# POOL scatters nine expert outputs ahead of the last two sends, and expert numbers come in words of eight, read behind the up passes

**Profile.** How to read it: one execution, slowest core, us unless ns; L and a number is a source line. 1 busy time by engine, 2 the same in 40 slices (tenths; PEclk the granted TensorE clock), 3 DMA queues, 4 the chain that set the end, 5 groups by cost and what they waited for, 6 DMA issues and landing times.

```text
span 347.5 us, 7224 instructions
## 1 busy us (share of the span) xinstructions
PE 269.1 (77%) x1618; PEld 204.0 (59%) x1618; DVE 254.7 (73%) x1037; ACT 201.2 (58%) x533; POOL 178.1 (51%) x173
## 2 busy tenths in 40 slices
PE   4998958989997797987589978899999999930000
PEld 1554645668785465765458757687777778820000
DVE  0557769998849999999836767867776777620794
ACT  2657765575667586757545565455555565520266
POOL 0596850000073754275553047777777777773720
PEclk9999999999999999999857999999999999985555
DMA  7940000000013511011134311134444311113935
GB/s 221 355 140 2 0 1 1 2 0 3 0 45 88 229 33 39 10 48 32 40 94 110 87 49 47 56 116 118 113 113 118 103 41 50 47 48 102 373 101 151
DMA packets 26077, 28.87 MB, mean 83 GB/s; under 512 B 5029, under 2 KB 20647, under 8 KB 25652
## 3 DMA queue, kind: packets, MB, share of 16 engines
q1 hardware_dynamic: 20196, 17.28, 16.8%
q0 software_dynamic: 4848, 10.60, 9.4%
q10 hardware_dynamic: 992, 0.53, 0.6%
HBM read 17.27 MB, written 11.58 MB: 83 GB/s over the span
## 4 chain that ended last, share of the span: by engine, by line
PE 38%; DVE 23%; issue 16%; POOL 10%; ACT 7%; DMA 3%; SPq 1%; DVEq 0%; ACTq 0%; POOLq 0%
PE PS L547 6%; PE PS L527 6%; POOL spare L1319 5%; PE PS L529 4%; PE PS L528 4%; PE PS L454 3%; PE PS L536 3%; POOL spare L1323 3%; DVE pr L896 2%; PE PS L517 2%; POOL expert_out L1359 2%; DVE hh L1128 2%; DVE pr L889 2%; PE PS L441 1%; DMA kT<-expert_out 1%
## 5 line engine op out<-in xcount | busy, mean ns | idle before, releaser
L1346 POOL DMA_INDIRECT buckets<-rows,posi x64 | 64.5, 1008 | 108.3 <-DVE posi L1022 73.6
L1128 DVE TENSOR_TENSOR hh<-PS,sg 128x256 f32<-128x256 f32 x71 | 30.1, 424 | 30.4 <-ACT sg L745 28.4
L745 ACT ACTIVATE sg<-PS 128x256 f32<-128x256 f32 x71 | 27.2, 384 | 41.7 <-PE PS L529 41.2
L547 PE MATMUL PS<-wdn,hT 128*128 x284 | 44.0, 278 | 0.7 <-DVE sil L1147 0.6
L1359 POOL DMA_INDIRECT expert_out<-sil,xg x39 | 38.2, 981 | 11.9 <-issue 9.8
L454 PE MATMUL PS<-vp,pT 128*128 128x128 f32 x288 | 39.2, 282 | 4.2 <-DVE xres L908 3.5
L527 PE MATMUL PS<-spare,xgl 128*128 x71 | 35.7, 503 | 6.3 <-DVE hh L1128 5.4
L429 PE MATMUL PS<-kT,qT 128*128 128x512 f32 (+3 forms) x96 | 36.8, 493 | 3.5 <-ACT kT L636 2.7
L454 PEld LDWEIGHTS PS<-vp,pT 128*128 128x128 f32 x288 | 35.2, 194 | 6.3 <-issue 5.1
L547 PEld LDWEIGHTS PS<-wdn,hT 128*128 128x128 f32 x284 | 37.7, 193 | 1.3 <-issue 1.3
L1359 POOL DMA_INDIRECT expert_out<-pr,ex x32 | 31.5, 983 | 9.8 <-issue 7.0
(11 more groups left out here) (180 smaller groups left out, 630.6 us busy)
## 6 DMA issues: line engine op xcount, KB each, us to landing
xg<-buckets SPq DMA_DIRECT2D x39, 65.5 KB, 2.0
ex<-buckets SPq DMA_DIRECT2D x32, 65.5 KB, 2.0
xres<-in_mu POOLq DMA_DIRECT2D x1, 2048.0 KB, 12.3
wup<-in_wupT SPq DMA_DIRECT2D x1, 2048.0 KB, 8.3
qT<-expert_out SPq DMA_DIRECT2D x8, 256.0 KB, 5.3
kT<-expert_out SPq DMA_DIRECT2D x8, 256.0 KB, 5.8
out<-kT SPq DMA_DIRECT2D x8, 256.0 KB, 2.3
wup<-in_muT SPq DMA_DIRECT2D x1, 1024.0 KB, 9.3
```

What stands on the lines that cost most here:

```text
L547: last = mm(PS[:, 4, 0:D], hT[:, j % 2, k * P:(k + 1) * P], wdn[:, bass.ds(e * HIDDEN + k * D, D)], start=k == 0, stop=k == 1)
L745: ac(sg[:, j % 2, :], PS[:, 1 + j % 2, HIDDEN:2 * HIDDEN], ACT.Silu).then_inc(S_si, 1)
L1128: tt(hh[:, j % 2, :], PS[:, 1 + j % 2, 0:HIDDEN], sg[:, j % 2, :], ALU.mult).then_inc(S_h, 1)
L1346: gp.indirect_dma_start(buckets, bass.IndirectOffsetOnAxis(ap=posi[:, g % SLOTS, k, t:t + 1], axis=0), rows[:, g % SLOTS, t, k, :], None). ...
```

**Timings so far.**

| What | Before |
|---|---|
| median of 3 runs | 349.16 us |
| the profiled execution's own time | 349.39 us |
| its span | 347.5 us |
| PE busy | 269.1 us (77%) |
| DVE busy | 254.7 us (73%) |
| ACT busy | 201.2 us (58%) |
| POOL busy | 178.1 us (51%) |
| L1346, the sends: 64 | 64.5 us, 1008 ns each |
| L1359, the scatters: 39 and 32 | 38.2 and 31.5 us, 981 and 983 ns each |

**Reference program.**

```python
def _L0_ffn_ref(x, norm_scale, w_router, w_up, w_down):
    skip = x
    xn = rms_norm(x, norm_scale)
    scores = (xn @ w_router.T).astype(jnp.float32)
    scores_topk, idx = jax.lax.top_k(scores, TOP_K)          # 2 of 8 experts
    weights = jax.nn.softmax(scores_topk, axis=-1)
    xf = jnp.broadcast_to(xn[..., None, :], (B, S, TOP_K, D)).reshape(-1, D)
    ids = idx.reshape(-1)
    up = moe_linear(xf, ids, w_up)                           # 128 -> 512
    u, gate = jnp.split(up, 2, axis=-1)
    h = u * jax.nn.silu(gate)
    down = moe_linear(h, ids, w_down)                        # 256 -> 128
    ...
    return out + skip

x = _layernorm(x + _L0_attn_ref(x, ...))
x = _layernorm(x + _L0_ffn_ref(x, ...))
```

**Change tried.** POOL scatters the tiles 0 to 8 after it has sent the groups 0 to 5, then sends the groups 6 and 7, then scatters the rest. A word holds the expert numbers of eight tiles (9 words) where it held six (12 words). A word other than the first is read after the up product of its beat; before, it was read ahead of that product.

```diff
-DIGITS = 6
+DIGITS = 8
 ...
         IN_TAIL = STEPS - TAIL_STEP
+        SCATTERED_FIRST = IN_TAIL - 2 * LEAD
 ...
                 if j + 3 < FTILES:
                     turn_rows(j + 3)
-                if b % DIGITS == 0 and b // DIGITS < WORDS:
+                if b == 0:
+                    words[0] = word(0)
+                if 0 <= j + 2 < FTILES:
+                    up(j + 2)
+                if b % DIGITS == 0 and 0 < b // DIGITS < WORDS:
                     if b // DIGITS == FIRST_WORDS:
                         pe.wait_ge(S_tabd, 1)
                     words[b // DIGITS] = word(b // DIGITS)
-                if 0 <= j + 2 < FTILES:
-                    up(j + 2)
                 if 0 <= j + 1 < FTILES:
                     turn_h(j + 1)
 ...
-            for g in range(NG):
+            for g in range(NG - 2):
                 send(g)
 ...
-            for j in range(FTILES):
+            for j in range(SCATTERED_FIRST):
+                scatter(j)
+            send(NG - 2)
+            send(NG - 1)
+            for j in range(SCATTERED_FIRST, FTILES):
                 scatter(j)
```

**Effect.** New time over old: 0.975, so faster.

340.61 us, the median of 4 runs (339.32 to 342.19), against 349.02 us, the median of 4 runs of the kernel before (347.64 to 350.81). The ratio is 0.975, with a 95% interval of 0.9715 to 0.9786. The forecast was 339.5 us, 337.5 to 342.8.

The account below looks back on a forecast made before the run. POOL's queue of scatters was taken to bound the expert stage before and after, with TensorE's last result just ahead of it; 349.16 - 9.6 = 339.5 us, 337.5 to 342.8 in 8 of 10 cases.

Parts of the forecast that it names:

- The step on POOL's queue: End of expert stage: nine scatters moved ahead save 11.6 us, group 6 starts 2.0 later; last scatter starts 9.6 us earlier.
- The step on the reads: TensorE's beats: nine word reads behind the up product, hidden by its three matmuls, give back about 6 us; last result near 302.5.
- reads that are not hidden: TensorE's beats: only the fall from nine reads to seven helps; last result at 307.3, time 342 us.
- The rival that a read behind up drains the matmuls first: TensorE's beats: each of seven reads costs 1.7 us, last result 314.3, time about 349.2 us; chance of same time 0.03.
- the forecast 305.1: POOL's queue: its last scatter was to start at about 305.1 us in place of 314.70.

**Why the prediction was right in its sum, and which terms were mis-sized.**

**The main cause, shown.** The expert stage ends at the later of two things: POOL's queue of scatters, and the last weighted result. POOL bound before: its last scatter started 6 us after the last result. It had stood idle for 17 us ahead of the sends of group 6, the last group but one, while finished tiles waited for their scatter: tile 0 from 186.80 us on. With nine scatters put there, 62 in place of 71 run behind the sends, and the last one starts at 306.14 in place of 314.70 us, 8.56 us earlier; the time fell by 8.4 us, from 349.02 to 340.61. With four scatters there in place of nine it was 344.11 us.

**That neither part is enough, shown.** With POOL's new order alone the kernel took 345.02 us, 4.2 under the 349.20 of its runs of the kernel before: the queue was short enough, but the last result came only at 309.20, and the last scatter waited for it. With the new words alone (eight expert numbers in a word in place of six, read behind the up product) it took 349.69 us, no gain, though the last result came 4.8 us earlier. Together they give 8.4 us, twice what the better one gives alone.

**The step on POOL's queue: right, and its delay mis-sized.** Nine scatters of 1.287 us taken out were 11.6 us, as forecast. The delay of the first send of group 6, forecast at 2.0 us (to 206.0), measured 2.83 (206.86). The prediction gave the scatter of tile 8 the 1.3 us of a full queue, 0.98 of them busy and 0.30 ahead of it. POOL was waiting there, and the scatter started 0.86 us behind its result. That makes 0.6 us; the result of tile 8 itself came 0.3 us later. The scatters behind the sends then began 2.97 us later than before, and 11.58 - 2.97 is the measured 8.6 us where 9.6 were forecast.

**The step on the reads: the direction right, the hiding overstated.** The prediction had the three up matmuls cover the read of a word completely, 6 us in all, and the last result at 302.5; it came at 304.59, 2.1 us later. A beat (TensorE's round of work for one tile) with a read took 2.21 us before; now the one at 251.44 took 1.72 against 1.49 for its neighbour, and PE's weight load behind the up product idled for 0.34 us. A read behind up is thus mostly, not wholly, covered. With the words alone the last result came at 303.89, so about 1.4 of the 2.1 us are the reads, 0.2 for each of seven; the other 0.7 are the side effect told below. With words of eight tiles read ahead of up the kernel took 343.06 us, where the prediction had 342 for reads that are not hidden, and its last result came at 307.92: the place of the read is worth 2.5 us of the time, and the number of reads alone would have left TensorE as the bound. The rival that a read behind up drains the matmuls first and costs 1.7 us is excluded, as a read cost some 0.2 us there.

The Trainium skill, DMA: Bandwidth & Descriptors, section "Latency and other measured facts", gives a `tensor_load` a floor of about 600 ns. If the read of a word is such a load, which no run here shows, this case agrees roughly: with the words read ahead of up, the up product's weight load behind each of the last six reads idled for 0.57 to 0.76 us, and the profile shows no releaser.

**A side effect that was not foreseen.** The program loads the rows of tile 32 only when all sends have landed. The sends now end later while TensorE comes to tile 32 sooner, so the load's queue waited 1.3 us for the sends (L306), and tile 32's turn waited for its load. The rows of the changed kernel (the waits of the SP queue; the timeline of PE and its weight loads):

```profile
SPq L306 <- DMA buckets<-rows,posi: 1.3, 1, 1.3
...
236.68 0.49 PE L528 MATMUL PS<-spare,xgl 128*128 x1
...
238.52 0.14 PEld L518 LDWEIGHTS PS<-ident,xg 128*128 128x128 f32 x1 [0.41 <-DMA xg<-buckets]
...
238.92 0.49 PE L528 MATMUL PS<-spare,xgl 128*128 x1
```

With the words alone, where the sends end earlier, the profile shows neither wait, and the same beat takes 1.48 us in place of 2.24:

```profile
236.79 0.49 PE L528 MATMUL PS<-spare,xgl 128*128 x1
...
238.27 0.48 PE L528 MATMUL PS<-spare,xgl 128*128 x1
```

The last result there came 0.7 us earlier (303.89 against 304.59). The wait cost nothing of the time: 304.59 plus 0.86 is 305.45, still 0.7 us ahead of POOL's last scatter. By these rows a shorter queue could still bring some 0.7 us with TensorE as it is, an estimate that was not tried.

**A part of luck.** That POOL still binds, as the prediction has it, came true by these 0.7 us alone, and because both chains ended later than forecast. Had POOL's queue been free at the forecast 305.1 and the last result come when it did, the scatter would have waited for it, until about 305.45 by the same estimate.

**What to carry to other kernels.**

An engine that works in program order may idle behind a wait while its later work is ready; look for a long idle stretch ahead of a queue that ends the stage, and put ready work there, as far as the delay it adds to the waiting work allows. When two chains end within a few microseconds, shorten both: the later one alone gives no more than the distance to the other, here 4.2 of 8.4 us, and the other alone gave nothing. A scalar read for which an engine stands idle, here 0.7 us each, belongs behind a batch of queued work, where it cost some 0.2 us here; fewer reads and a better place add up.

**What the runs showed of the hardware beyond what was expected.**

In these runs an indirect scatter on POOL started 0.30 us behind the end of the one before when its input was ready, but 0.86 to 0.88 us behind its input when POOL was waiting for it: 0.86 for tiles 7 and 8 after the change, 0.87 for the last scatter with POOL's order alone, 0.88 with the words read ahead of up.

The 0.98 us of a scatter on POOL's row is not the time of its data: the last scatter after the change is busy from 306.14 to 307.12, and the chain of waits gives its transfer until 308.22. The Trainium skill, Perfetto Trace Analysis, section "DMA Instruction — SWDGE (GPSIMD)", has the profile end such an instruction when its descriptors are written, not when the data has moved. The trace agrees in that the transfer outlasts the row, by 1.10 us; what the row's end marks no run here shows.
